# A five-layer fp32 image network on one core: the loads of the big weight matrices issued from GpSimd instead of SyncE

## The chip, the core and the metric

The kernel runs on one core of one Trainium2 chip. Such a core has TensorE (PE; its weight loads are shown apart as PEld), VectorE (DVE), ScalarE (ACT), GpSimd (POOL) and SyncE (SP), which work in parallel and wait for each other by semaphores, and 16 DMA engines that move data between the device's memory (HBM) and the core's own memory (SBUF). A DMA is issued by one of the engines; each issuing engine has a queue of its own. The metric is the time in device microseconds. The median of 3 runs of the kernel before is 748.66 us (748.53 to 748.69).

## The reference

The image x has 16 channels and 64 x 64 pixels. Four layers follow each other; the second and the fourth are the same function with other weights.

```
x = L0(x, style)                  # statistics of x and style under a 13 x 13 Gaussian; style's mean and deviation put on x
x = L1(x, weights of L1)          # attention over patches, attention over windows, their sum added to x
x = L2(x, w1, b1, w2, b2)         # conv 3x3, relu, conv 3x3, added to x
x = L3(x, weights of L3)          # as L1

def L1(x, ...):                                     # PD = 1024, WD = 16384
    fl = ln(patches(x));  pw = attn(fl, Wqk_p)      # Wqk_p 1024 x 2048
    pv = heads(fl @ Wv_p)                           # 1024 x 1024
    pf = merge(pw @ pv + dwconv(pv)) @ Wout_p       # 1024 x 1024
    ww = attn(ln(pooled(x)), Wqk_w)                 # 1024 x 2048
    wv = heads(ln(windows(x)) @ Wv_w)               # Wv_w 16384 x 1024: 67 MB
    wf = merge(off_diagonal(ww) @ wv + dwconv(wv)) @ Wout_w     # Wout_w 1024 x 16384: 67 MB
    return x + rearranged(diagonal(ww) * pf + wf)
```

All is float32. The weights of the two attention layers are 319 MB together, and each is used once.

## The kernel before

**Slots and halves.** The weights are cut into *slots* of 128 partitions x 2048 numbers (1 MB). An attention layer (`L` = 0 and 1 in the code) uses 152 slots in a fixed order: 8 of `Wqk_p`, 4 of `Wv_p`, 8 of `Wqk_w`, 4 of `Wout_p`, 64 of `Wv_w`, 64 of `Wout_w`. After the last product of a slot TensorE adds one to `slots_used`; `used(L, s)` is the count at which `s` slots of layer `L` have been used.

**Where they land.** `ring` holds 16 slots, a *turn*, in two halves of 8 slots (8,192 KB, 64 KB on each partition). `extra` holds 4 slots (4,096 KB, 32 KB on each partition) and is loaded twice a layer: with the first 4 slots, and with the 4 of `Wout_p`. The first two halves of a layer are slots 4 to 19. Then come 8 turns: four for `Wv_w` and four for `Wout_w`. The first half of the first turn is loaded in two quarters of 4 slots. The very last half of layer 1 comes in six pieces (`last`, 3,072 to 256 KB).

**Who issues.** SyncE issues every DMA of the kernel, in one program from top to bottom (lines 246 to 307), so in one queue: the images and constants, for each layer `load_end` (into `extra`) and `load_half` (into `ring`), then the pieces and the stores. Before a load it waits until `slots_used` says that the place is free. Every landing adds 16 to a semaphore: `extra_landed`, `half_landed[b]` for the halves, `last_landed[n]` for the pieces. At the start of layer 1 `load_end(1, 0)` follows the last half of layer 0 with no wait of its own.

**Who consumes.** TensorE waits in `first_there` for the first loads and in `half_there` for the halves, by a count that it works out from the layer and the turn. L403, L412, L420 and L468 are the products of the first 24 slots, L484 those of `Wv_w` and L511 those of `Wout_w`; L555 the last pieces. Between the layers stands a chain of small steps on TensorE, VectorE and ScalarE: the last group of `Wout_w` is added to the image, two convolutions (L533 to L538), then mean and variance (L380 to L394), then L403 of layer 1.

**GpSimd** fills constants and zeros at the start and then does two multiplications a layer (L686 and L688), in `_(pool)`; it issues no DMA.

Of the kernel before, what the change touches and what calls it, by code (L numbers as in the profile page):

```python
# [33 lines left out]
SLOT = 2048  # L34
QUARTER = 4
HALF = 8
TURN = 2 * HALF
# [12 lines left out]
S_VW = S_OUTP + N_OUTP  # L50
S_OUTW = S_VW + N_VW
PER_LAYER = S_OUTW + N_OUTW
TURNS = N_VW // TURN
GROUP = PD // P
N_HALVES = (TURN + N_VW + N_OUTW) // HALF
# [5 lines left out]
def piece_at(n):  # L61

    at = sum(4 * (c1 - c0) * (h1 - h0) for c0, c1, h0, h1 in LAST_PIECES[:n])
    c0, c1, h0, h1 = LAST_PIECES[n]
    return at, at + 4 * (c1 - c0) * (h1 - h0)
# [52 lines left out]
def build(nc, images, blurs, const, const_low, window_gains, small, l2w, ends, halves, last, out, windows_last):  # L118
    with ExitStack() as ctx:
        def sb(name, *shape):  # L120
            return ctx.enter_context(nc.sbuf_tensor(name, list(shape), F32))

        def sem(name):
            return ctx.enter_context(nc.semaphore(name))


        ring = sb("ring", P, TURN * SLOT)
# [46 lines left out]
        def a3(i, n):  # L174
            return area[i][:, :].rearrange("p (a b) -> p a b", b=n)
# [3 lines left out]
        gains_landed, small_landed = sem("gains_landed"), sem("small_landed")  # L179
        extra_landed = sem("extra_landed")  # L180
        half_landed = [sem(f"half_landed{b}") for b in range(2)]
        slots_used = sem("slots_used")
        last_landed = [sem(f"last_landed{n}") for n in range(len(LAST_PIECES))]
        wide_ready, narrow_ready, wide_copied = sem("wide_ready"), sem("narrow_ready"), sem("wide_copied")
# [47 lines left out]
        def used(L, s):  # L232

            return L * PER_LAYER + s
# [10 lines left out]
        @block.sync  # L245
        def _(sp):
            sp.dma_start(l0_in[:, :, :], images).then_inc(images_landed, 16)
            sp.dma_start(cst[:, 0:C_WIDE], blurs).then_inc(blurs_landed, 16)

            def load_end(L, n):  # L250
                sp.dma_start(extra[:, :], ends[2 * L + n]).then_inc(extra_landed, 16)

            def load_small():
                sp.dma_start(area[0][:, :], window_gains).then_inc(gains_landed, 16)
                sp.dma_start(area[1][0:2 * N_SMALL, 0:P], small).then_inc(small_landed, 16)
                sp.dma_start(cst[:, C_WIDE:C_LOW], const).then_inc(const_landed, 16)
                sp.dma_start(cst[0:LOW, C_LOW:], const_low).then_inc(const_landed, 16)
                sp.dma_start(l2[:, :], l2w).then_inc(l2_landed, 16)

            def load_half(L, t, b, lo=0, hi=HALF):  # L260

                sp.dma_start(ring[:, (b * HALF + lo) * SLOT:(b * HALF + hi) * SLOT],
                             halves[t * 2 + (L * N_HALVES + 2 + b)][:, lo * SLOT:hi * SLOT]).then_inc(half_landed[b], 16)

            for L in range(2):
                load_end(L, 0)
                if L == 0:
                    load_small()
                if L:
                    sp.wait_ge(slots_used, used(L, -HALF))  # L270
                load_half(L, -1, 0)
                if L:
                    sp.wait_ge(slots_used, used(L, 0))
                else:
                    sp.wait_ge(image_turned, 1)
                load_half(L, -1, 1)
                sp.wait_ge(slots_used, used(L, QUARTER))
                load_end(L, 1)

                sp.wait_ge(slots_used, used(L, 2 * QUARTER))  # L280
                load_half(L, 0, 0, 0, QUARTER)
                sp.wait_ge(slots_used, used(L, 3 * QUARTER))
                load_half(L, 0, 0, QUARTER, HALF)
                sp.wait_ge(slots_used, used(L, 5 * QUARTER))
                load_half(L, 0, 1)
                with sp.Fori(1, 2 * TURNS - L) as t:
                    for b in range(2):
                        sp.wait_ge(slots_used, t * TURN + (used(L, S_VW) + b * HALF - HALF))
                        load_half(L, t, b)

            t = 2 * TURNS - 1
            sp.wait_ge(slots_used, used(1, S_VW) + t * TURN - HALF)
            load_half(1, t, 0)
            for n, landed in enumerate(last_landed):
                lo, hi = piece_at(n)
                sp.wait_ge(slots_used, used(1, S_VW) + t * TURN - HALF + (hi + SLOT - 1) // SLOT)
                sp.dma_start(ring[:, HALF * SLOT + lo:HALF * SLOT + hi], last[:, lo:hi]).then_inc(landed, 16)

            sp.wait_ge(rows_copied, 2)
            for wy in range(2):  # L300
                sp.dma_start(out[wy], out_rows[wy * WIN:wy * WIN + LAST, :]).then_inc(rows_stored, 16)
            sp.wait_ge(wide_copied, 1)
            sp.dma_start(windows_last[:, 0:WIDE], area[5][:, 0:WIDE]).then_inc(rows_stored, 16)
            sp.wait_ge(last_copied, 1)
            sp.dma_start(windows_last[:, WIDE:BANK], area[5][:, WIDE:BANK]).then_inc(last_stored, 16)
            sp.wait_ge(last_stored, 16)
            sp.wait_ge(rows_stored, 16 * 3)
# [3 lines left out]
        def _(pe):  # L311
# [5 lines left out]

            def half_there(L, t, b):

                fills = (N_HALVES // 2 + 1, N_HALVES // 2)[b]  # L320
                before = 1 if t is None else (3, 2)[b]
                pe.wait_ge(half_landed[b], (0 if t is None else t) * 16 + 16 * (L * fills + before))

            def first_there(L, s):
                if s in (0, S_VW - QUARTER):
                    pe.wait_ge(extra_landed, 16 * (2 * L + (2 if s else 1)))
                elif s in (QUARTER, QUARTER + HALF):
                    half_there(L, None, s // HALF)
# [48 lines left out]
            with pe.Fori(0, 2) as L:  # L377
# [74 lines left out]
                for h in range(HEADS):  # L452
                    b, h2, hh, a = h % 2, h // 2, h // 4, h % 4 // 2
# [22 lines left out]
                with pe.Fori(0, TURNS) as i:  # L476
                    for k in range(TURN):
                        if k % HALF == 0:
                            pe.wait_ge(staged, i * 2 + (2 * TURNS * L + k // 8 + 1))
                            half_there(L, i, k // HALF)  # L480
                        w = slot_of(S_VW + k).rearrange("p (j n) -> p j n", j=4)
                        for j in range(4):
                            at = k % 8 * 8 + j // 2 * 4
                            m = mm(bank[0][32 * j:32 * j + 4, :], stage[:, k // 8, at:at + 4], w[:, j], start=False, stop=False)  # L484
                        m.then_inc(slots_used, 1)
# [17 lines left out]
                def group(L, i, g):  # L503
                    for h in range(GROUP):
                        if h == 0 and g == 0:
                            pe.wait_ge(wf_ready, L + 1)
                        if h == 0:
                            half_there(L, i + TURNS, g)
                        w = slot_of(S_OUTW + g * GROUP + h).rearrange("p (j n) -> p j n", j=4)
                        for j in range(4):  # L510
                            m = mm(bank[6 + g][32 * j:32 * j + 32, :], wf_t[:, h, :], w[:, j],  # L511
                                   start=(h == 0), stop=(h == GROUP - 1))
                        m.then_inc(slots_used, 1)
                    return m
# [155 lines left out]
        def _(pool):  # L670
# [8 lines left out]
            for L in range(2):  # L679
# [7 lines left out]
                pool.wait_ge(centered, 2 * L + 2)  # L687
                g.tensor_tensor(a3(7, NWIN), a3(2, NWIN), vv[:, V_WNG:V_WNG + P].unsqueeze(2).to_broadcast([P, P, NWIN]), ALU.mult).then_inc(gained_w, 1)  # L688


        @block.vector
        def _(dve):
# [313 lines left out]
```

## Time and profile before

| | us |
|---|---|
| median of 3 runs | 748.66 |
| the profiled execution | 748.7 |
| its span, first to last instruction | 747.0 |
| TensorE busy | 433.9 |
| VectorE busy | 90.8 |
| GpSimd busy | 9.3 |
| share of the 16 DMA engines' time taken by the bulk queue's packets | 99.5% |

The profile's page gives the busy time of each engine, the DMA queues (packets, MB, share of the 16 engines' span), the chain of work that ended last, and the DMA issues with the median time from issue to landing. In the chain each piece has its start, its length and what it was; a DMA's piece ends with its landing. In a table by stretches each engine has its busy time and, in brackets, its number of instructions; at the end stand the granted clock of TensorE as a share of full speed, the share of the DMA engines and what they moved in GB/s. In a timeline of an engine each row has a start, a length, the line, the tiles out<-in and a count; in square brackets stands how long the engine had been idle and what ended that. SPq is SyncE's own sequencer, which issues the DMAs; L is a line of the kernel before.

### The profile page before, as it was taken

To read this page: it belongs to the slowest core of one execution; us is meant where nothing else is said; L and a number is where in the kernel's file an instruction comes from. 1 tells how busy PE (TensorE), PEld (TensorE's weight loads), DVE (VectorE), ACT (ScalarE), POOL (GpSimd) and SP (SyncE) were. 2 spreads that over 40 slices of the span, in tenths; PEclk is the share of its full clock that TensorE was granted. 3 is DMA by queue.
4 is the path that set the end of the run, shared out by engine and by line. 5 is a ranking of instruction groups with operands and counts; after the bars stand their busy time and mean duration, and the time that the engine had idled before them with its cause. 6 is when DMAs were issued, how large, how long until landed. Compare 5 with 4: busy or idle time off the path is not lost.

```text
span 747.0 us, 6899 instructions
## 1 busy us (share of the span) xinstructions
PE 433.9 (58%) x3011; PEld 130.4 (17%) x3011; DVE 90.8 (12%) x254; ACT 38.3 (5%) x80; POOL 9.3 (1%) x21
## 2 busy tenths in 40 slices
PE   6598934444446544545577988544544464455458
PEld 5233200000001111111122332000000021111113
DVE  3766100000002000000005171000000020000000
ACT  2111100000000000000001010000000000000000
POOL 2100000000000000000001000000000000000000
PEclk9599966776677677677687999777777787777779
DMA  9999999999999999999999999999999999999998
GB/s 393 436 406 424 464 411 435 446 432 428 435 446 415 432 440 449 418 428 446 419 437 435 425 427 440 446 425 428 442 446 421 425 446 428 435 432 446 421 416 342
DMA packets 7924, 320.51 MB, mean 429 GB/s; under 512 B 1049, under 2 KB 1585, under 8 KB 2153
## 3 DMA queue, kind: packets, MB, share of 16 engines
q1 hardware_dynamic: 7913, 320.35, 99.5%
q8 instruction: 8, 0.13, 0.1%
q14 instruction: 3, 0.02, 0.0%
HBM read 319.86 MB, written 0.49 MB: 429 GB/s over the span
## 4 chain that ended last, share of the span: by engine, by line
DMA 64%; PE 31%; DVE 3%; ACT 1%; issue 1%; SPq 0%; DVEq 0%; ACTq 0%
DMA ring<-halves 60%; PE bank L484 10%; PE bank L511 9%; PE bank L403 4%; DMA ring<-last 4%; PE bank L420 2%; PE bank L412 2%; PE bank L535 1%; PE bank L388 1%; PE bank L334 1%; PE bank L316 0%; DMA cst<-blurs 0%; DVE ring L718 0%; PE bank L380 0%; PE bank L339 0%
## 5 line engine op out<-in xcount | busy, mean ns | idle before, releaser
L484 PE MATMUL bank<-ring,stage 128*4 128x512 f32 x1024 | 141.7, 715 | 145.3 <-DMA ring<-halves 145.3
L511 PE MATMUL bank<-ring,wf_t 128*32 128x512 f32 x960 | 138.9, 744 | 124.5 <-DMA ring<-halves 124.5
L484 PEld LDWEIGHTS bank<-ring,stage 128*4 128x4 f32 x1024 | 27.0, 97 | 259.7 <-DMA ring<-halves 159.2
L511 PEld LDWEIGHTS bank<-ring,wf_t 128*32 128x32 f32 x960 | 34.0, 133 | 219.1 <-DMA ring<-halves 119.1
L931 DVE TENSOR_TENSOR image<-bank,image 128x32 f32 (+1 forms) x30 | 5.1, 193 | 275.9 <-PE bank L316 275.9
L896 DVE COPY wv_t<-bank 128x32 f32<-128x32 f32 x2 | 0.4, 192 | 291.7 <-PE bank L316 291.7
L316 PE MATMUL bank<-ident,area 128*128 128x128 f32 (+1 forms) x117 | 18.3, 284 | 12.2 <-ACT area L652 11.1
L652 ACT COPY area<-bank 128x512 f32<-128x512 f32 x15 | 8.8, 585 | 279.5 <-PE bank L511 279.5
L403 PE MATMUL bank<-extra,area 128*64 128x512 f32 x64 | 17.5, 710 | 3.3 <-DVE area L805 3.3
L468 PE MATMUL bank<-extra,area 128*64 128x512 f32 x64 | 17.6, 712 | 2.0 <-DVE area L870 2.0
L316 PEld LDWEIGHTS bank<-ident,area 128*128 128x128 f32 (+1 forms) x117 | 12.5, 141 | 31.7 <-ACT area L652 23.8
L640 ACT COPY stage<-area 128x64 f32 x16 | 3.9, 242 | 222.2 <-PE bank L484 208.9
L420 PE MATMUL bank<-ring,pooled_n 128*32 128x512 f32 x128 | 14.6, 595 | 0.0
L846 DVE SCALAR_TENSOR_TENSOR conv_p<-v_pad,vec,conv_p 128x636 f32<-128x636 f32 x16 | 14.1, 880 | 0.4
L403 PE MATMUL bank<-ring,area 128*64 128x512 f32 x64 | 14.1, 592 | 0.0
L412 PE MATMUL bank<-ring,area 128*64 128x512 f32 x64 | 14.1, 592 | 0.0
L555 PE MATMUL bank<-ring,wf_t 128*32 128x384 f32 (+1 forms) x128 | 7.7, 381 | 0.2 <-DMA ring<-last 0.2
L403 PEld LDWEIGHTS bank<-extra,area 128*64 128x64 f32 x64 | 5.3, 165 | 14.1 <-issue 14.1
L468 PEld LDWEIGHTS bank<-extra,area 128*64 128x64 f32 x64 | 5.4, 160 | 12.7 <-issue 12.7
L686 POOL TENSOR_TENSOR area<-area,vec 128x512 f32<-128x512 f32 x2 | 2.1, 1041 | 393.5 <-DVE area L780 393.5
L388 PE MATMUL bank<-area,ones 128*128 128x512 f32 x4 | 4.2, 1141 | 4.3 <-ACT area L606 4.3
L334 PE MATMUL bank<-cst,ring 128*128 128x128 f32 x16 | 3.8, 431 | 4.9 <-DMA cst<-blurs 4.9
(202 smaller groups left out, 208.8 us busy)
## 6 DMA issues: line engine op xcount, KB each, us to landing
extra<-ends SPq DMA_DIRECT2D x4, 4096.0 KB, 17.6
ring<-halves SPq DMA_DIRECT2D x4, 4096.0 KB, 21.9
ring<-last SPq DMA_DIRECT2D x1, 3072.0 KB, 21.4
ring<-last SPq DMA_DIRECT2D x2, 1536.0 KB, 24.8
ring<-last SPq DMA_DIRECT2D x1, 1024.0 KB, 27.8
ring<-last SPq DMA_DIRECT2D x1, 768.0 KB, 28.8
ring<-halves SPq DMA_DIRECT2D x33, 29.5
ring<-images SPq DMA_DIRECT2D x1, 512.0 KB, 3.7
```

The source lines that it names most:

```text
L316: return mm(dst, src, ident[0:rows, 0:rows], start=True, stop=True, is_transpose=True)
L334: m = mm(bank[pair // 4][:, pair % 4 * P:pair % 4 * P + P], l0_in[:, 2 * pair:2 * pair + 2, :].rearrange("p c x -> p (c x)"), cc("blur_y") ...
L388: mm(bank[0][:, :], ones, area[1][:, :], start=True, stop=True).then_inc(var_sums, 1)
L403: m = mm(bank[4 + m2][b * 64:b * 64 + 64, :], fl[:, s - S_QKP, :], w[:, m2, b], start=(s == S_QKP), stop=(s == S_VP - 1))
L412: m = mm(bank[6][b * 64:b * 64 + 64, :], fl[:, kt, :], w[:, t, b], start=(kt == 0), stop=(kt == KT - 1))
L420: m = mm(bank[7][32 * j:32 * j + 32, :], pooled_n[:, s - S_QKW, :], w[:, j * BANK:(j + 1) * BANK], start=(s == S_QKW), stop=(s == S_OUTP - 1))
L468: m = mm(bank[4][f * 64:f * 64 + 64, :], a3(8, TOK)[:, h, :], w[:, t, f], start=(h == 0), stop=(h == HEADS - 1))
L484: m = mm(bank[0][32 * j:32 * j + 4, :], stage[:, k // 8, at:at + 4], w[:, j], start=False, stop=False)
L511: m = mm(bank[6 + g][32 * j:32 * j + 32, :], wf_t[:, h, :], w[:, j], start=(h == 0), stop=(h == GROUP - 1))
L555: m = mm(dst, wf_t[:, h, :], w[:, h - h0, j], start=(h == 0 and c0 == 0), stop=(h == HEADS - 1))
L652: sc.copy(area[4 + g][:, :], bank[6 + g][:, :]).then_inc(group_copied, 1)
L846: then(v.scalar_tensor_tensor(conv_p[:, 0:159, 0:4], src, wt, conv_p[:, 0:159, 0:4], ALU.mult, ALU.add))
```

## The change

Loads of the turns and of the last pieces are issued by GpSimd, in the same order, with the same conditions on `slots_used` and of the same sizes. They have semaphores of their own (`turn_landed`), and TensorE's `half_there` waits for these by new counts. GpSimd issues layer 0's after its two multiplications of that layer, and those of layer 1 after the two of layer 1. SyncE keeps the images and constants, the two loads into `extra` and the first two halves of each layer, and the stores. Since the turns no longer stand ahead of them in SyncE's program, the wait for `used(1, -HALF)` (8 slots of layer 0 still to be used) now stands ahead of `load_end(1, 0)` too, where it stood only ahead of the half behind it. The memory that holds descriptors for GpSimd's queue goes from 256 to 1024 bytes a partition.

```diff
--- before.py
+++ after.py
@@ -179,6 +179,7 @@
         gains_landed, small_landed = sem("gains_landed"), sem("small_landed")
         extra_landed = sem("extra_landed")
         half_landed = [sem(f"half_landed{b}") for b in range(2)]
+        turn_landed = [sem(f"turn_landed{b}") for b in range(2)]
         slots_used = sem("slots_used")
         last_landed = [sem(f"last_landed{n}") for n in range(len(LAST_PIECES))]
         wide_ready, narrow_ready, wide_copied = sem("wide_ready"), sem("narrow_ready"), sem("wide_copied")
@@ -257,44 +258,20 @@
                 sp.dma_start(cst[0:LOW, C_LOW:], const_low).then_inc(const_landed, 16)
                 sp.dma_start(l2[:, :], l2w).then_inc(l2_landed, 16)
 
-            def load_half(L, t, b, lo=0, hi=HALF):
-
-                sp.dma_start(ring[:, (b * HALF + lo) * SLOT:(b * HALF + hi) * SLOT],
-                             halves[t * 2 + (L * N_HALVES + 2 + b)][:, lo * SLOT:hi * SLOT]).then_inc(half_landed[b], 16)
-
             for L in range(2):
+                if L:
+                    sp.wait_ge(slots_used, used(1, -HALF))
                 load_end(L, 0)
                 if L == 0:
                     load_small()
-                if L:
-                    sp.wait_ge(slots_used, used(L, -HALF))
-                load_half(L, -1, 0)
+                sp.dma_start(ring[:, 0:HALF * SLOT], halves[L * N_HALVES]).then_inc(half_landed[0], 16)
                 if L:
                     sp.wait_ge(slots_used, used(L, 0))
                 else:
                     sp.wait_ge(image_turned, 1)
-                load_half(L, -1, 1)
+                sp.dma_start(ring[:, HALF * SLOT:TURN * SLOT], halves[L * N_HALVES + 1]).then_inc(half_landed[1], 16)
                 sp.wait_ge(slots_used, used(L, QUARTER))
                 load_end(L, 1)
-
-                sp.wait_ge(slots_used, used(L, 2 * QUARTER))
-                load_half(L, 0, 0, 0, QUARTER)
-                sp.wait_ge(slots_used, used(L, 3 * QUARTER))
-                load_half(L, 0, 0, QUARTER, HALF)
-                sp.wait_ge(slots_used, used(L, 5 * QUARTER))
-                load_half(L, 0, 1)
-                with sp.Fori(1, 2 * TURNS - L) as t:
-                    for b in range(2):
-                        sp.wait_ge(slots_used, t * TURN + (used(L, S_VW) + b * HALF - HALF))
-                        load_half(L, t, b)
-
-            t = 2 * TURNS - 1
-            sp.wait_ge(slots_used, used(1, S_VW) + t * TURN - HALF)
-            load_half(1, t, 0)
-            for n, landed in enumerate(last_landed):
-                lo, hi = piece_at(n)
-                sp.wait_ge(slots_used, used(1, S_VW) + t * TURN - HALF + (hi + SLOT - 1) // SLOT)
-                sp.dma_start(ring[:, HALF * SLOT + lo:HALF * SLOT + hi], last[:, lo:hi]).then_inc(landed, 16)
 
             sp.wait_ge(rows_copied, 2)
             for wy in range(2):
@@ -317,9 +294,10 @@
 
             def half_there(L, t, b):
 
-                fills = (N_HALVES // 2 + 1, N_HALVES // 2)[b]
-                before = 1 if t is None else (3, 2)[b]
-                pe.wait_ge(half_landed[b], (0 if t is None else t) * 16 + 16 * (L * fills + before))
+                if t is None:
+                    pe.wait_ge(half_landed[b], 16 * (L + 1))
+                else:
+                    pe.wait_ge(turn_landed[b], t * 16 + 16 * (L * (2 * TURNS + 1 - b) + 2 - b))
 
             def first_there(L, s):
                 if s in (0, S_VW - QUARTER):
@@ -686,6 +664,29 @@
                 g.tensor_tensor(a3(8, TOK), a3(0, TOK), vv[:, V_PNG:V_PNG + 8].unsqueeze(2).to_broadcast([P, 8, TOK]), ALU.mult).then_inc(gained, 1)
                 pool.wait_ge(centered, 2 * L + 2)
                 g.tensor_tensor(a3(7, NWIN), a3(2, NWIN), vv[:, V_WNG:V_WNG + P].unsqueeze(2).to_broadcast([P, P, NWIN]), ALU.mult).then_inc(gained_w, 1)
+
+                def load_turn(t, b, lo=0, hi=HALF):
+                    pool.dma_start(ring[:, (b * HALF + lo) * SLOT:(b * HALF + hi) * SLOT],
+                                   halves[t * 2 + (L * N_HALVES + 2 + b)][:, lo * SLOT:hi * SLOT]).then_inc(turn_landed[b], 16)
+
+                pool.wait_ge(slots_used, used(L, 2 * QUARTER))
+                load_turn(0, 0, 0, QUARTER)
+                pool.wait_ge(slots_used, used(L, 3 * QUARTER))
+                load_turn(0, 0, QUARTER, HALF)
+                pool.wait_ge(slots_used, used(L, 5 * QUARTER))
+                load_turn(0, 1)
+                with pool.Fori(1, 2 * TURNS - L) as t:
+                    for b in range(2):
+                        pool.wait_ge(slots_used, t * TURN + (used(L, S_VW) + b * HALF - HALF))
+                        load_turn(t, b)
+
+            t = 2 * TURNS - 1
+            pool.wait_ge(slots_used, used(1, S_VW) + t * TURN - HALF)
+            load_turn(t, 0)
+            for n, landed in enumerate(last_landed):
+                lo, hi = piece_at(n)
+                pool.wait_ge(slots_used, used(1, S_VW) + t * TURN - HALF + (hi + SLOT - 1) // SLOT)
+                pool.dma_start(ring[:, HALF * SLOT + lo:HALF * SLOT + hi], last[:, lo:hi]).then_inc(landed, 16)
 
 
         @block.vector
@@ -964,7 +965,7 @@
     def arr(name):
         return np.ascontiguousarray(inputs[name])
 
-    nc = bacc.Bacc("TRN2", target_bir_lowering=False, num_devices=1, dynamic_dma_scratch_size=256)
+    nc = bacc.Bacc("TRN2", target_bir_lowering=False, num_devices=1, dynamic_dma_scratch_size=1024)
     arrays = {}
 
     def dram(name, a):
```

SyncE's queue between the layers, from the loop of layer 0's turns to layer 1's first quarters, before (`ends` are the loads into `extra`, `halves` those into `ring`; 16384 numbers a partition are a half, 8192 a quarter or a load into `extra`):

```order
L262 ISA [waits slots_used]
L262 DMA ring<-halves 128x16384
L286 REGISTER_ALU
L286 COMPARE_AND_BRANCH
L251 DMA extra<-ends 128x8192
L262 DMA ring<-halves 128x16384 [waits slots_used] x2
L251 DMA extra<-ends 128x8192 [waits slots_used]
L262 DMA ring<-halves 128x8192 [waits slots_used] x2
```

SyncE's queue now, from layer 0's second half to the stores; the row with x2 is layer 0's second load into `extra` and layer 1's first, each with a wait:

```order
L272 DMA ring<-halves 128x16384 [waits image_turned]
L252 DMA extra<-ends 128x8192 [waits slots_used] x2
L267 DMA ring<-halves 128x16384
L272 DMA ring<-halves 128x16384 [waits slots_used]
L252 DMA extra<-ends 128x8192 [waits slots_used]
L278 DMA out<-extra 28x1024 [waits rows_copied]
```

The loop of the turns has gone from this queue; layer 1's first load into `extra` waits for the count that the half behind it waited for.

GpSimd's queue before, from the last fill with zeros to its end:

```order
L677 MEMSET conv_w 128x72
L686 TENSOR_TENSOR area8<-area0,vec 128x512 [waits centered,vec_copied]
L688 TENSOR_TENSOR area7<-area2,vec 128x512 [waits centered]
L686 TENSOR_TENSOR area8<-area0,vec 128x512 [waits wv_ready,centered,vec_copied]
L688 TENSOR_TENSOR area7<-area2,vec 128x512 [waits centered]
L119 UNCONDITIONAL_BRANCH
```

GpSimd's queue now, from the loop of layer 0's turns to the first loads of layer 1's:

```order
L669 ISA [waits slots_used]
L669 DMA ring<-halves 128x16384
L678 REGISTER_ALU
L678 COMPARE_AND_BRANCH
L664 TENSOR_TENSOR area8<-area0,vec 128x512 [waits wv_ready,centered,vec_copied]
L666 TENSOR_TENSOR area7<-area2,vec 128x512 [waits centered]
L669 DMA ring<-halves 128x8192 [waits slots_used] x2
L669 DMA ring<-halves 128x16384 [waits slots_used]
```

The loads have moved in here, and the two multiplications of layer 1 stand behind all turns of layer 0.

## Rows read from the trace of the kernel before

**Rows 1.** The page: span, busy time of the engines, DMA queues.
```profile
span 747.0 us, 6899 instructions
PE 433.9 (58%) x3011; PEld 130.4 (17%) x3011; DVE 90.8 (12%) x254; ACT 38.3 (5%) x80; POOL 9.3 (1%) x21
...
q1 hardware_dynamic: 7913, 320.35, 99.5%
q8 instruction: 8, 0.13, 0.1%
```

**Rows 2.** The page: the chain that ended last, by line.
```profile
DMA ring<-halves 60%; PE bank L484 10%; PE bank L511 9%; PE bank L403 4%; DMA ring<-last 4%; PE bank L420 2%; PE bank L412 2%; PE bank L535 1%; PE bank L388 1%; PE bank L334 1%; PE bank L316 0%; DMA cst<-blurs 0%; DVE ring L718 0%; PE bank L380 0%; PE bank L339 0%
```

**Rows 3.** Stretches: four turns; before and at the layers' boundary; layer 1's turns.
```profile
core 0: us, PE busy (x) PEld busy (x) DVE busy (x) ACT busy (x) POOL busy (x), PEclk, DMA share, GB/s
104.90:259.70 154.80, 77.83 (x533) 16.36 (x533) 4.53 (x20) 2.39 (x7) 0.00 (x0) 0.71 1.00 434
347.00:386.00 39.00, 20.37 (x140) 5.69 (x140) 0.69 (x4) 1.19 (x3) 0.00 (x0) 0.74 1.02 440
386.00:410.00 24.00, 17.99 (x56) 6.27 (x58) 9.92 (x23) 2.44 (x5) 2.13 (x2) 0.85 0.98 423
474.00:706.00 232.00, 114.63 (x803) 26.58 (x797) 6.20 (x30) 4.73 (x11) 0.00 (x0) 0.74 1.00 434
```

**Rows 4.** The chain in order of time, layer 0's stream: start, length, what.
```profile
104.87 9.29 PE bank L484 x64
...
114.33 29.20 DMA ring<-halves
...
143.58 8.72 PE bank L484 x64
...
259.68 8.72 PE bank L511 x64
...
346.51 29.24 DMA ring<-halves
```

**Rows 5.** Timeline of SyncE's issues from 340 to 475 us.
```profile
347.05 0.34 SPq L251 DMA_DIRECT2D extra<-ends  x1
366.27 18.55 SPq L262 DMA_DIRECT2D ring<-halves  x2
418.41 0.33 SPq L251 DMA_DIRECT2D extra<-ends  x1
```

**Rows 6.** DMA issues at 347, 366, 384 and 418 us, microseconds to landing last.
```profile
extra<-ends SPq DMA_DIRECT2D x1, 4096.0 KB, 38.4
...
ring<-halves SPq DMA_DIRECT2D x1, 38.5
...
ring<-halves SPq DMA_DIRECT2D x1, 39.9
...
extra<-ends SPq DMA_DIRECT2D x1, 4096.0 KB, 15.7
```

**Rows 7.** Timeline of TensorE, first 24 slots: layer 0, then layer 1.
```profile
104.87 1.89 PE L484 MATMUL bank<-ring,stage 128*4 128x512 f32 x8 [12.31 <-DMA ring<-halves]
...
409.51 8.86 PE L403 MATMUL bank<-extra,area 128*64 128x512 f32 x32 [1.67 <-DVE area L805]
...
446.65 8.78 PE L468 MATMUL bank<-extra,area 128*64 128x512 f32 x32 [1.02 <-DVE area L870]
...
472.98 2.74 PE L484 MATMUL bank<-ring,stage 128*4 128x512 f32 x12 [9.15 <-DMA ring<-halves]
```

**Rows 8.** SyncE's first stores; three single transfers, microseconds to landing last.
```profile
740.88 0.78 SPq L301 DMA_DIRECT2D out<-extra  x2
...
ring<-images SPq DMA_DIRECT2D x1, 512.0 KB, 3.7
...
ring<-last SPq DMA_DIRECT2D x1, 256.0 KB, 29.1
...
windows_last<-area SPq DMA_DIRECT2D x1, 64.0 KB, 1.6
```

## The prediction

> **What bounds the kernel now.** I read the page's head and queues first [rows 1], then the chain that ended last [rows 2], the stretches [rows 3], the chain in order of time [rows 4], and last the single loads at the two places where the change alters their order [rows 5 to 7].
>
> TensorE is busy 58% of the 747.0 us span; the one bulk queue, q1, keeps the 16 DMA engines busy for 99.5% of it and moves 320.35 MB [rows 1]. The chain gives 60% to DMAs that write `ring` [rows 2]. In the stream TensorE starts on every second half at 104.87, 143.58 and so on, and at 259.68 us: four turns in 154.8 us, 38.70 us a turn [rows 4]. A turn is 2 x 8.389 MB, so the queue runs at 433.5 GB/s, and one half takes 19.35 us. It does so in both layers alike: 434 GB/s in the stretch that holds the four turns [rows 3]. 320.35 MB at that rate is 739 us of the 747.0. So time can only change in three ways: the rate of the stream, a moment in which no load is queued, or the end behind the last piece.
>
> How deep is the queue? A half that is issued at 114.33 lands 29.20 us later [rows 4]; its own transfer takes 19.35 us, so it stood in line for 9.85 us. At every step of the stream the issuer has that much time in hand. At the boundary between the layers it is less, and that decides this prediction.
>
> **The change part by part.**
>
> *The stream.* 32 halves (268.4 MB: 16 in layer 0, and in layer 1 15 whole ones and one in six pieces) move from SyncE's queue to GpSimd's. SyncE's issue costs 0.33 us each [rows 5]. How long GpSimd needs for one no row shows; up to 9.85 us of it would be hidden in the stream [rows 4]. GpSimd is busy for 9.3 us in the whole span [rows 1], all of it outside the stream, and its two multiplications of layer 1 stand behind an issue whose condition was met at 346.51, long before their input is there. What the issue costs: 0, and its cover is the waiting in line.
>
> *The rate.* No row shows a bulk load on GpSimd's queue. The bytes, the partitions and the row of 64 KB per partition are the same, and the same 16 engines move them, so I take the 433.5 GB/s of [rows 4]: 0 us. Bounds: the slowest and the fastest of the nearby stretches of bulk loading, 423 and 440 GB/s [rows 3]. 268.4 MB take 618.4 us at 434, 634.5 at 423 and 610.0 at 440: from -8.4 to +16.1 us. I stay near zero since the 434 come from the rows that hold these very loads; 423 and 440 are from the mixture at the boundary.
>
> *The boundary between the layers.* Before, everything is one line: the last half of layer 0 is issued at 346.51 and lands at 375.75 [rows 4], the load into `extra` is issued at 347.05 right behind it [rows 5], lands 38.4 us later, at 385.45, the first half of layer 1 is issued at 366.27 and lands at 404.8, and the next, issued at about 384.5, lands at 424.4 [rows 5, 6]. The second load into `extra` is issued at 418.41 and lands at 434.1 [rows 5, 6]: in line behind the one before, with 6.0 us in hand. Since 434.1 less 424.4 is 9.7 us, the 4,194 KB of it moved at full rate, with no gap.
>
> Now SyncE's line has no halves of the stream in it, and the first load into `extra` waits for the same count as the half behind it, that is until 366.27. At that time the last half of layer 0 still has 375.75 - 366.27 = 9.5 us to go, and it sits in the *other* queue. Two queues now share the engines. No byte is added, so the engines lose nothing by this; but the half that TensorE waits for lands later, by some d, and with it all that follows in a fixed chain: L511's last group, the convolutions, the statistics, L403 at 409.51 [rows 7], and its fourth slot, which releases the second load into `extra`.
>
> When does d cost time? That load needs its start-up and 9.7 us. The start-up lies between 1.4 us (the last store: 64 KB in 1.6 us, of which 0.15 us is transfer) and 2.5 us (the images: 512 KB in 3.7 us, of which 1.2 us is transfer) [rows 8]; I take 1.4, which is from an idle queue late in the run, as here. To land at 434.1 it must be issued by 423.0, so d may be 4.6 us (3.5 with the larger start-up). Beyond that the engines stand still, microsecond for microsecond.
>
> How large is d? The new load's rows begin about 1 us after its issue; the half then has 8.5 us left, on each engine 3.5 rows of 2.42 us (19.35 us / 8 rows). A row of `extra` is half as long, 1.21 us. If an engine takes rows of the two queues in turn, 3 or 4 short rows come in between: d is 3.6 to 4.8 us, 4.2 in the middle. If it divides its bytes evenly, d is 8.5 us. If it finishes what it has begun, d is 0. The trace has no row with two bulk queues, so this is not settled by it; beside q1 the engines saw only a few small packets of instructions, 0.13 MB in q8 [rows 1]. I take turns by rows as the middle: d = 4.2, under the 4.6 that are free. **Cost 0**, bounds 0 and 1.3 us (d = 4.8 with 2.5 us of start-up).
>
> The Trainium skill ("DMA: Bandwidth & Descriptors", Queues, rings and completion order) says that each engine goes round its queues and drains a whole packet, typically 9 to 17 descriptors, before it switches. A half gives each engine 8 rows and a completion entry, so by that rule the half under way would finish first: d would be 0 and the sum the same as mine, with more in hand. No run here shows it.
>
> *Behind the boundary* the same delay meets larger reserves. GpSimd's first quarters of layer 1 go beside the second load into `extra`, which at worst takes twice its 9.7 us and lands by 443.8; L468, which reads it, starts at 446.65, later by the same d [rows 7]. The second half of the turn is late for TensorE by 9.15 us there, and it waits for the DMA [rows 7], so 4.2 us more before it costs nothing. In layer 0 the same crossing can delay L468 by a microsecond, against 12.31 us for which TensorE then waits [rows 7]. Cost 0.
>
> *The end.* Six pieces go to GpSimd's queue, with 20 us of loads ahead of them. The two stores of 112 KB are issued at 740.88 [rows 8], before the last pieces land (256 KB, 29.1 us after their issue [rows 8]). Before, they stood in line behind them; now their own queue lets them pass. 224 KB are 0.53 us, and the 192 KB store that follows 0.45 us. The pieces, on which TensorE, the copy and the last store wait, land later by that: 0 to 1.0 us, I take **+0.5**, the first two stores alone.
>
> *Sum.* The profiled execution took 748.7 us, 1.7 more than its span, and is within 0.1 of the median. 748.7 + 0 (rate) + 0 (boundary) + 0.5 (end) = **749.2 us**. A measurement of this kernel can tell about 0.2%, 1.5 us, from no change.
>
> **The rivals.**
>
> *A: the boundary starves (slower).* The engines divide bytes evenly. d is 8.5 us, 3.9 more than is free, or 5.0 with the larger start-up. The place is the second load into `extra`, it decides from d = 4.6 us on, and it gives 748.7 + 0.5 + 3.9 = 753.1, up to 754.2. For it: the margin under turns by rows is only 0.4 us. Against it: rows are long, and an engine has to change between them for this.
>
> *B: the software queue streams more slowly.* By the lower bound 765.3; each per cent of the rate in between is 6.2 us. For it: no row excludes it. Against it: the data path is the same and the entries are few and long.
>
> *C: it streams faster.* By the upper bound 740.8; a gain over 1.5 us needs 0.33% more, above 435 GB/s. For it: 440 GB/s stand in one stretch [rows 3]. Against it: 434 in both long stretches looks like a ceiling of what moves the bytes, which a queue doesn't lift. The Trainium skill ("DMA: Bandwidth & Descriptors", Anatomy of one DMA) fits loads from GpSimd with 2.0 us and 436 GB/s; that rate would make each half 0.11 us shorter, an estimate of -3.5 us for 32, so 745.7. No run here shows it.
>
> *D: the software queue doesn't hold two loads at a time*, so that start-up and completion are exposed at each: 32 x 1.4 to 2.5 us [rows 8] is 45 to 80 us, 794 to 829. The change gives the descriptor memory 1,024 bytes a partition, 64 entries of 16 bytes, and a half needs 9 per engine, so seven fit. Unlikely.
>
> That nothing is moved can't be: the order shows the loads on GpSimd.
>
> **How the numbers follow.** Forecast 52% (748.7 to 751.0: 0 to 1.3 at the boundary, 0 to 1.0 at the end), A 20%, B 13%, C 12%, D 3%. Range 746.5 to 755: all of the forecast, all of A, the mild ends of B (under +1%) and of C (over -0.3%), together about 82%. Faster by over 0.2%: most of C, 9%. Within: 47 of the forecast's 52, 3 of C, 2 of B, 52%. Slower: A, D, the rest of B and the forecast's upper end, 39%.
>
> **What would show it.** The starts of L484 and L511 (now other line numbers) 38.70 us apart as before: the rate is the same; 38.3 or less is C, 39.1 or more is B. At the boundary: the last half of layer 0 lands some 4 us later than 375.75 and L403 starts about as much later than 409.51; if that is 8 us, the second load into `extra` lands late and GB/s dips there (A); if 0, the queues finish what they began. At the end the last pieces' landing to the span's end is as before, about 3 us, and the stores leave before them. I am wrong if the stream's rate moves at all, or if the boundary's delay passes 4.6 us.

## The result, and the profile after

| | us |
|---|---|
| before, median of 7 runs | 748.66 |
| changed, median of 7 runs | 752.75 (750.74 to 753.65) |
| ratio, with its 95% interval | 1.0047 (1.0037 to 1.0057) |
| profiled execution of the changed kernel | 750.74, span 749.0 |

The changed kernel is slower by 0.47%, some 3.5 us (its median by 4.1), and its runs scatter over 3 us where six of the seven of the kernel before lie within 0.2. The execution that was profiled is the fastest of the seven; a second profile, taken with the experiments, is of a run of 752.13 us, nearer to the median.

The head and the queues of the changed kernel's page (q0 is the new queue; as in [rows 1]):

```profile
span 749.0 us, 6897 instructions
PE 437.7 (58%) x3011; PEld 130.6 (17%) x3011; DVE 90.8 (12%) x254; ACT 38.3 (5%) x80; POOL 30.2 (4%) x60
...
q0 software_dynamic: 5552, 268.44, 82.9%
q1 hardware_dynamic: 2297, 51.91, 16.3%
q8 instruction: 8, 0.13, 0.1%
```

The bytes are where the change put them: 268.44 MB in the software queue. Its chain in order of time, as in [rows 4] (start, length, what), shows the stream of layer 1 and the last half of layer 0:

```profile
347.00 32.37 DMA ring<-halves
...
473.14 9.49 PE bank L462 x64
...
483.30 28.51 DMA ring<-halves
511.85 8.92 PE bank L462 x64
...
666.67 10.03 PE bank L489 x64
```

From 473.14 to 666.67 are five turns of 38.71 us, against 38.70 before. So the rate did not move. But the last half of layer 0 landed at 379.37, 3.6 us later than before (375.75). GpSimd's issue of it is this row of its timeline:

```profile
347.00 0.53 POOL L669 DMA_DIRECT2D ring<-halves  x1 [19.37 <-PE bank L489]
```

Its issues take 0.53 us each, the longest of them 0.72, and in the stream each is made before the load ahead of it has landed. What follows the late half is late by as much. SyncE's second load into `extra` of layer 1, as in [rows 5], and TensorE's first group of layer 1, as in [rows 7]:

```profile
421.90 0.33 SPq L252 DMA_DIRECT2D extra<-ends  x1
...
413.04 8.82 PE L381 MATMUL bank<-extra,area 128*64 128x512 f32 x32 [1.68 <-DVE area L806]
```

421.90 instead of 418.41, and 413.04 instead of 409.51. The stretch from 421 to 427 us, in which the engines wait for that load, in the kernel before, in the changed one and in its second profile (the last two numbers are the DMA share and GB/s):

```profile
421.00:427.00 6.00, 6.00 (x30) 2.01 (x28) 0.69 (x1) 0.59 (x1) 0.00 (x0) 1.00 0.96 415
...
421.00:427.00 6.00, 6.00 (x30) 2.01 (x28) 0.00 (x0) 0.00 (x0) 0.00 (x0) 1.00 0.81 317
...
421.00:427.00 6.00, 6.00 (x30) 2.08 (x28) 0.00 (x0) 0.00 (x0) 0.00 (x0) 1.00 0.73 268
```

Here the engines stand still: 0.81 and 0.73 of full, where the kernel before had 0.96. At the end SyncE's stores are issued at 740.99, as before, but the last piece lands later. From the chain and the timeline of the changed kernel:

```profile
715.64 30.18 DMA ring<-last
...
740.99 0.79 SPq L278 DMA_DIRECT2D out<-extra  x2
...
745.86 0.43 PE L533 MATMUL bank<-ring,wf_t 128*32 128x128 f32 x8 [0.26 <-DMA ring<-last]
...
746.68 0.36 SPq L282 DMA_DIRECT2D windows_last<-area  x1
```

In the kernel before the last store's row was:

```profile
745.04 0.36 SPq L305 DMA_DIRECT2D windows_last<-area  x1
```

The last piece lands at 745.82 (issue plus 30.18); before it was 744.2 (issue at 715.1 plus 29.1). The last store is issued at 746.68, where it was 745.04. Of the 2.0 us that this profile's span is longer, 1.6 stand here; the other 0.4 is the last store itself, which lands 2.0 us after its issue instead of 1.6 [rows 8].

### The profile page after: what moved, and what is told of

It is laid out like the page before. It is cut to its first block, busy times and chain, and to the rows that moved or that the text cites. A ratio compares the mean times of both kernels' runs of the same rounds, so it can differ in the third digit from the quotient of the medians.

```text
span 749.0 us, 6897 instructions
## 1 busy us (share of the span) xinstructions
PE 437.7 (58%) x3011; PEld 130.6 (17%) x3011; DVE 90.8 (12%) x254; ACT 38.3 (5%) x80; POOL 30.2 (4%) x60
## 3 DMA queue, kind: packets, MB, share of 16 engines
q0 software_dynamic: 5552, 268.44, 82.9%
## 4 chain that ended last, share of the span: by engine, by line
DMA 63%; PE 29%; issue 4%; DVE 3%; ACT 1%; POOL 0%; POOLq 0%; SPq 0%; DVEq 0%; ACTq 0%
DMA ring<-halves 58%; PE bank L462 10%; PE bank L489 9%; PE bank L381 4%; DMA ring<-last 4%; PE bank L390 2%; PE bank L513 1%; PE bank L366 1%; PE bank L312 1%; DMA cst<-blurs 0%; DVE ring L719 0%; PE bank L358 0%; PE bank L317 0%; PE bank L511 0%; PE bank L515 0%
## 5 line engine op out<-in xcount | busy, mean ns | idle before, releaser
L462 PE MATMUL bank<-ring,stage 128*4 128x512 f32 x1024 | 143.8, 724 | 139.7 <-DMA ring<-halves 139.7
L669 POOL DMA_DIRECT2D ring<-halves x33 | 17.8, 539 | 581.7 <-PE bank L462 305.9
L293 PEld LDWEIGHTS bank<-ident,area 128*128 128x128 f32 (+1 forms) x117 | 12.5, 141 | 31.8 <-ACT area L630 23.8
```

What stands on the lines that cost most here:

```text
L293: return mm(dst, src, ident[0:rows, 0:rows], start=True, stop=True, is_transpose=True)
L669: pool.dma_start(ring[:, (b * HALF + lo) * SLOT:(b * HALF + hi) * SLOT], halves[t * 2 + (L * N_HALVES + 2 + b)][:, lo * SLOT:hi * SLOT]).t ...
```

## The experiments

Theory 1: the boundary and the end cost, the software queue itself doesn't. Theory 2: the software queue streams unevenly. Theory 3: only the boundary costs, in some runs by much. The kernel before, in the same rounds, had 748.66 to 748.70 us.

**The split mirrored.** SyncE keeps the turns, the pieces and the stores; GpSimd gets the other loads:

```diff
+  GpSimd, layer 0:  wait used(0, QUARTER); load_end(0, 1)
+                    wait used(1, -HALF);   load_end(1, 0); first half of layer 1
+                    wait used(1, 0);       second half of layer 1
+  GpSimd, layer 1:  wait used(1, QUARTER); load_end(1, 1)
   SyncE:            turns, pieces, stores as in the kernel before
```

> The split mirrored: SyncE's hardware queue keeps the turns, the pieces and the stores; GpSimd issues the second load into extra of layer 0 and all first loads of layer 1. The boundary between the layers still has two queues, the stream and the end have the old one. Theory 1 (the cost is small at the boundary, the rest at the end, where the stores pass the last pieces): 749.0 us, at most 0.6 over the kernel before, with runs within 0.5 of each other. Theory 2 (the software queue streams unevenly): 748.9, no scatter. Theory 3 (the boundary starves in some runs, by up to 3 us): 750 to 753, with a scatter of 2 us or more.

Measured: 751.09 us (750.48 to 751.54), ratio 1.0030 (1.0019 to 1.0042). So the loss is there when the turns come from the hardware queue too. It is larger than theory 1 had it for the boundary, and the scatter is smaller than theory 3 had it.

**One software queue.** All loads from layer 0's second load into `extra` on are GpSimd's, in the old order, and `load_end(1, 0)` follows the last half of layer 0 with no wait:

```diff
   GpSimd:  ... load_turn(7, 1) of layer 0
+           load_end(1, 0)
+           wait used(1, -HALF); first half of layer 1
+           wait used(1, 0);     second half of layer 1
```

> All loads from layer 0's second load into extra on are in GpSimd's queue, in the order of the kernel before, so no two bulk queues meet at the boundary; the stores stay with SyncE. Theory 1: 749.2 to 750.2, the end alone. Theory 2: 751 to 753 with the scatter of the changed kernel. Theory 3: 749.2, no scatter.

Measured: 749.24 us (748.66 to 750.38), ratio 1.0007 (0.9998 to 1.0015). A software queue with more bytes in it than the changed kernel's is 3 us faster than that. Theory 2 falls.

**The stores behind the pieces.** The changed kernel with the row stores and the wide store issued by GpSimd after the pieces:

```diff
-  SyncE:   wait rows_copied; 2 row stores; wait wide_copied; wide store
+  GpSimd:  (behind the pieces) the same
```

> The changed kernel with the row stores and the wide store issued by GpSimd too, so that they stand in line behind the last pieces again; the boundary is as changed. Theory 1: 0.5 to 1.0 us less than the changed kernel in the same rounds, about 751.8. Theories 2 and 3: no less than the changed kernel, 752.5, and the same scatter.

Measured: 750.69 us (749.64 to 752.68), ratio 1.0027 (1.0017 to 1.0036).

**The changed kernel again.**

> The changed kernel as it is, for its scatter beside the others and a second profile. All theories: 750.7 to 753.7. Theory 1 finds most of the excess behind 724 us in the profile, theory 3 between 366 and 440 us, theory 2 as turns longer than 38.70 us.

Measured: 752.45 us (750.71 to 753.46), ratio 1.0043 (1.0029 to 1.0057). The stores behind the pieces gave 1.8 us on the medians, more than theory 1's 0.5 to 1.0, but both kernels scatter over 3 us and half of the runs with the stores behind lie below 750.7; better pairs follow. In both profiles the boundary shows how the scatter arises. The last group of layer 0 and the issue of the second load into `extra`, first in the changed kernel's first profile, then in that with the stores behind:

```profile
379.42 8.54 PE L489 MATMUL bank<-ring,wf_t 128*32 128x512 f32 x64 [11.74 <-DMA ring<-halves]
...
379.41 9.94 PE L484 MATMUL bank<-ring,wf_t 128*32 128x512 f32 x64 [12.05 <-DMA ring<-halves]
...
414.25 9.61 PE L376 MATMUL bank<-extra,area 128*64 128x512 f32 x32 [1.48 <-DVE area L806]
...
423.90 0.33 SPq L252 DMA_DIRECT2D extra<-ends  x1
```

The half landed at the same time in both. TensorE then took 9.94 instead of 8.54 us for the same group and 9.61 instead of 8.82 for the first four slots of layer 1, so the load was issued at 423.90 instead of 421.90. The two stretches with the last group, in the same order (the granted clock is the third number from the end):

```profile
379.40:389.40 10.00, 9.19 (x68) 2.53 (x68) 0.00 (x0) 0.59 (x1) 0.00 (x0) 0.85 1.06 455
...
379.40:389.40 10.00, 9.94 (x64) 2.34 (x64) 0.00 (x0) 0.00 (x0) 0.00 (x0) 0.71 1.04 449
```

The mean granted clock was 0.85 in one and 0.71 in the other, a mixture of the levels of 2.4 and 1.2 GHz. Before the group TensorE had waited 11.7 and 12.1 us for the half. So the chain from the half to the load is 42.5 us in one execution and 44.5 in another. In the second profile of the changed kernel the load was issued in between, at 423.00.

**Shorter rows.** If an engine takes rows of its two queues in turn, it is the length of the other queue's rows that makes the half late. The changed kernel with layer 1's first load into `extra` in four DMAs, one a slot:

```diff
-  load_end(1, 0): extra[:, 0:4 slots]                  # rows of 32 KB
+  load_end(1, 0): extra[:, slot k], for k in 0 to 3    # rows of 8 KB
```

> The changed kernel with layer 1's first load into extra cut into four of 1,024 KB, so that its rows are 8 KB (0.30 us) instead of 32 KB. If the engines take rows of the two queues in turn, the last half of layer 0 is late by 3 to 4 rows of 0.30 us: it lands at 376.6 to 377.0 instead of 379.4, the second load into extra is issued at about 419.5 to 421 instead of 422 to 424, and the boundary costs nothing: 750 to 750.7, some 2 us less than the changed kernel. If the engines divide bytes, the cut changes nothing: 379.4 and 752.5.

Measured: 749.54 us (749.03 to 750.43), ratio 1.0010 (1.0001 to 1.0019): some 3 us less than the changed kernel. Its chain, and the stretch at the boundary:

```profile
347.21 29.27 DMA ring<-halves
376.48 0.04 issue
...
421.00:427.00 6.00, 6.00 (x30) 2.00 (x28) 0.69 (x1) 0.59 (x1) 0.59 (x1) 1.00 0.96 415
```

The half lands at 376.5 and the engines are as busy as before, 0.96. Only this one load was cut, so the boundary was the main cost.

**Longer rows.** The changed kernel with layer 1's first two loads in the other order:

```diff
-  load_end(1, 0); first half of layer 1
+  first half of layer 1; load_end(1, 0)
```

> The changed kernel with the order of layer 1's first two loads on SyncE turned round: the half with rows of 64 KB first, then the load into extra. By rows in turn the last half of layer 0 now meets rows of 2.42 us and is late by 7 to 8.5 us: it lands at 382.9 to 384.2, the second load into extra is issued at about 426 to 428, the engines stand still for 4 to 6 us: 755 to 758. If the boundary has no part in the time, it is as the changed kernel, 752.5.

Measured: 755.87 us (754.98 to 756.73), ratio 1.0092 (1.0078 to 1.0105). Its chain and its stretch:

```profile
346.60 36.32 DMA ring<-halves
...
421.00:427.00 6.00, 6.00 (x26) 1.92 (x24) 0.00 (x0) 0.00 (x0) 0.00 (x0) 0.86 0.05 22
```

The half lands at 382.9 and for nearly 6 us nothing is loaded.

**All in one software queue, stores too.** The edit of the one software queue and that of the stores together.

> One software queue for all loads from layer 0's second load into extra on, and the row stores and the wide store behind the pieces in it. Neither two bulk queues at the boundary nor stores that pass the pieces are left, only the queue itself is software. Theory 1 (the boundary and the end are the whole cost): 748.7, within 0.3 of the kernel before. Rival (the software queue costs by itself): 749.2 or more, as with the stores left on SyncE.

Measured: 748.74 us (748.49 to 750.63), ratio 1.0001 (0.9992 to 1.0010). The software queue costs nothing that can be measured, and against the one software queue with the stores on SyncE (749.24) the passing of the stores is 0.5 us.

**Lateness alone, 4 slots.** The kernel before with one edit:

```diff
-  sp.wait_ge(slots_used, used(L, QUARTER))
+  sp.wait_ge(slots_used, used(L, 2 * QUARTER if L else QUARTER))
   load_end(L, 1)
```

> The kernel before, with one queue, in which layer 1's second load into extra is issued 4 slots later, at 425.3 instead of 418.4 us. This measures the time in hand by itself, with no software queue. If 4.6 us were in hand, as predicted, 6.9 us cost 2.3: 751.0. If the engines that run ahead are dry from 422.4 us on and a start-up of 1 to 1.5 us follows, each of them stands still for 3.5 to 4.5 us, and the slowest for about 2: 750.7 to 752.7.

Measured: 754.44 us (753.06 to 755.11), ratio 1.0073 (1.0059 to 1.0086), more than either account gave. In the profile the load went out later than assumed, and landed 12.5 us after its issue:

```profile
427.18 0.33 SPq L251 DMA_DIRECT2D extra<-ends  x1
...
extra<-ends SPq DMA_DIRECT2D x1, 4096.0 KB, 12.5
...
421.00:427.00 6.00, 6.00 (x32) 2.00 (x30) 0.00 (x0) 0.00 (x0) 0.00 (x0) 1.00 0.13 55
```

427.18 is 8.8 us later than 418.41, not 6.9, since the half before it was late too in this execution, at 377.5. The run shows what the prediction lacked. A load's landing semaphore counts its 16 engines one by one; these are the times in the traces at which the first and the last of them had finished, for the changed kernel in its first profile:

```
                                   before           changed          4 slots late
second half of layer 1             422.3 / 424.4    422.3 / 424.4    422.4 / 425.9
second load into extra, layer 1    432.0 / 434.1    434.6 / 435.3    438.8 / 439.7
last whole half of layer 1         722.3 / 724.5    723.8 / 724.7    729.2 / 730.0
```

In the kernel before the engines are 2 us apart for the whole stream, from the first whole half on (35.1 / 37.0): some are ahead, some behind, and TensorE always waits for the last. With 4 slots late the load reached all of them within 0.9 us, from 427.18 + 1.9 on (438.8 less 9.7 us of transfer, less the issue). So an engine that was done at 422.4 stood still for 6.7 us, and the last for 3.2 or more.

**Lateness alone, 2 slots.** The same edit with `QUARTER + 2`, by which the load goes out about when the changed kernel issues it.

> The kernel before, one hardware queue, layer 1's second load into extra issued 2 slots later, at 421.9 us, where the changed kernel issues it at the earliest. If what the boundary costs is only this lateness: the load reaches idle engines 1.9 us after its issue (as in the run with 4 slots), at 423.8; the engines that run ahead, dry from 422.4, lose 1.4 us and the slowest nothing there, but they lose the lead that covers a later fetch of code: 749.5 to 751, between the kernel before and the run with 4 slots. If two queues are needed for a loss: 748.7.

Measured: 750.75 us (749.78 to 752.04), ratio 1.0031 (1.0018 to 1.0044). One hardware queue, no passing stores, and 2.1 us are lost by the lateness of one load alone.

**Both causes out.** The changed kernel with the short rows and the stores behind the pieces.

> Both causes taken out of the changed kernel at once, with its two queues left: layer 1's first load into extra in rows of 8 KB, and the row stores and the wide store behind the pieces in GpSimd's queue. If boundary and end are the whole excess: 748.7 to 749.0, that is 0.6 less than with the short rows alone (749.5) and level with the kernel before. If two queues cost something by themselves: 749.5 or more.

Measured: 748.98 us (748.75 to 750.10), ratio 1.0004 (0.9995 to 1.0014). Level with the kernel before, with two queues and a software queue for the stream; the stores gave 0.56 us here.

**The passing alone.** The kernel before with the row stores and the wide store on GpSimd.

> The kernel before, with one hardware queue for all loads, but the row stores and the wide store issued by GpSimd, so that they can pass the last pieces. This prices the passing alone: 0.5 to 1.0 us, 749.2 to 749.7. If the passing costs nothing and the end of the changed kernel is late for another reason: 748.7.

Measured: 748.72 us (748.52 to 749.44), ratio 1.0002 (0.9993 to 1.0012). A miss: no 0.5 us. From the landing of the second piece to that of the last there are 8.67 us, as in the kernel before, so the stores did not hold the pieces up. GpSimd's issue of the two row stores takes longer than SyncE's 0.78 us [rows 8], by its timeline in this run:

```profile
741.07 1.20 POOL L687 DMA_DIRECT2D out<-extra  x2 [335.41 <-ACT extra L659]
```

That this kernel's engines are 2 us apart, so that those ahead could move the stores while the last one finishes the pieces, is not the reason: they are 2.1 and 2.3 us apart in the shorter rows and in the one software queue as well, and there the passing costs time. Whether it is the later issue or that the stores stand in the software queue was not separated. The price of the passing in the changed kernel rests on the two pairs above (0.50 and 0.56) and on the landings, below.

## Why the prediction was right, and where it was off

The measured 752.75 us lies in the stated range, 746.5 to 755, and outside the forecast's own span, 748.7 to 751.0. It is in the range because the times of rival A and the mild end of B were put into it; B fell, and A, at 20%, had the place right and the condition wrong. So the range held by luck as far as the forecast's sum goes. The prediction's own signs of being wrong, a rate that moves or a delay over 4.6 us, did not show either: the boundary starved without them.

*The rate (0 us).* Right. 38.71 us a turn instead of 38.70, and a kernel with nearly everything in one software queue is level with the kernel before (1.0001). Rivals B and C fall. The Trainium skill ("DMA: Bandwidth & Descriptors", Anatomy of one DMA) fits loads from GpSimd with 436 GB/s; the turns give 433.5 here by either queue. Rival D falls too: GpSimd's issues stand some 20 us apart, each before the load ahead of it has landed.

*The delay d.* Right in mechanism and nearly in size. Rows in turn were taken, 3 or 4 of 1.21 us; the half landed 3.6 us late, which is 3 rows. The two other row lengths confirm it. From the landing of the half ahead to that of this one there are 19.35 us when nothing interferes. In the traces the half ahead landed at 356.2 and the half at 376.5 with rows of 8 KB, 0.95 us more than that, 3 rows of 0.30; with rows of 64 KB at 356.3 and 382.9, 7.25 us more, 3 rows of 2.42. An even division of bytes (rival A's own mechanism) would have given about 8.5 in all three; with rows of 64 KB the two accounts lie near each other, and it is the shorter rows that part them. The rule of the Trainium skill that was weighed ("DMA: Bandwidth & Descriptors", Queues, rings and completion order), a whole packet, typically of 9 to 17 descriptors, before an engine changes queues, does not describe these loads: had the half's 8 rows been one packet, d would have been 0, and it was 3.6 us.

*The time in hand (4.6 us).* This is the step that failed. It was worked out from landings, and a landing is that of the last of 16 engines. For the last one it was nearly right: done at 424.4, a start-up of 1.9 us (taken: 1.4), so 4.1 us behind the issue at 418.41. For the leading engines, done at 422.3, it was 2.0. With d at 3.6 they stood still, as the 0.81 in the stretch shows, while the last lost next to nothing: the load landed 1.2 us later, but the quarter behind it, which started on the other queue meanwhile, was only 0.2 us late in the first profile. That profile is of the fastest run; in the second, with the load issued at 423.00, the quarter was 1.3 us late and the last whole half 1.6 (726.1).

*What standing still costs* was taken as microsecond for microsecond, and more than that was lost. The lead of an engine goes with it: after the boundary the 16 are 0.7 us apart instead of 2.2, and still 0.9 at the last whole half (table above). The page's q8 is a fetch of code; one falls into the stretch from 734.0 to 735.6 in the kernel before and in the changed one:

```profile
q1 hardware_dynamic: 63, 0.69, 103.3%
q8 instruction: 1, 0.02, 4.2%
...
q0 software_dynamic: 68, 0.65, 98.2%
q8 instruction: 1, 0.02, 4.2%
```

In the kernel before the second of the pieces landed 3.7 us after the first (735.5 and 731.8), its plain transfer; in the changed kernel 4.6 us after it (736.6 and 732.0). A fetch that an engine with a lead had covered now delayed the landing by 0.9 us, and the delay stayed to the last piece. The trace does not name the engine of a packet, so that it was this fetch is read from the times. All 13 profiles agree with it. In each a fetch of 1.0 to 1.1 us begins between the landings of the first and the second piece, and they fall into two groups by the time at which layer 1's second load into `extra` was issued:

```
issued            engines apart, last whole half   first to second piece   profiles
418.1 to 420.7    2.1 to 2.5                       3.7                     5: before, the passing alone, shorter rows, both causes out, one software queue
421.4 to 427.3    0.4 to 0.9                       4.4 to 4.9              8: the others
```

The time in hand of the leading engines puts the border at about 420.4, 422.3 less 1.9; the one software queue, at 420.65, is the only profile a little beyond it that kept its lead.

*The chain's length* had no term either. It was taken as fixed and varies by 2 us with the granted clock. In the kernel before this is hidden by the time in hand; once that is used up, it shows: in the two profiles of the changed kernel the load was issued 1.1 us apart, and the runs are 1.4 us apart. This fits the scatter of the changed kernel, of which half is gone with the short rows (749.0 to 750.4). It also fits that all loads in one software queue lost the lead in its profiled run of 749.72 us, 1 us above its median: the load was issued at 421.40 there.

*The end (+0.5 us).* Right: 0.50 and 0.56 in two pairs, which the runs' scatter only just sets apart from 0. The landings show it without that scatter: from the second piece to the last there are 9.1 to 9.5 us in the five profiles in which SyncE's stores can pass GpSimd's pieces, and 8.5 to 8.7 in the eight others.

*The sum.* Boundary: 752.45 to 752.75 less 749.54, about 3 us, where 0 was taken with a bound of 1.3 and rival A had 3.9. End: 0.5 us as predicted. Together 3.5 of the 3.5 to 4 us. The 749.2 is the time of the changed kernel when the boundary does not starve: 749.24 and 749.54 were measured with that taken away. Rival A's place and its kind of loss came true; its condition, d over 4.6 us, did not hold, and was not needed.

Nothing here beats the kernel before; the best variants are level with it, since its stream leaves the engines nothing to gain.

## What to carry to other kernels

Two queues with bulk loads shared the DMA engines row by row here, so what is queued second in the other one delays the load that is waited for, by some rows of the other's length: cut its rows short, or keep both loads in one queue in the order in which they are needed. Count the time in hand from the engine that runs dry first, not from the landing, and add the variation of the chain that releases the next load. Where the bytes set the time, a load that is late once costs more than the gap, because the engines' lead over the slowest is gone for whatever comes later.

## What was not expected of the hardware

The 16 DMA engines are some 2 us apart in a stream of large loads and keep the distance until a gap lines them up: in the changed kernel 422.3 to 424.4 for one load before, 434.6 to 435.3 after the gap. This is no slow drift. In the kernel before the distance is 1.9 us from the first whole half to 403 us, and it is the number of engines behind that grows, with the fetches of code: 5 of the 16 landed more than 0.9 us after the first ahead of the fetch at 240.6, 6 after it, and 7 after that at 267.0. Of foreign rows 3 got in ahead of a load that was under way on the engine that was last, for rows of 8, 32 and 64 KB alike; the first engine to finish let in 3 of 8 KB, and 2 of the longer ones (21.78 us from the first landing of one half to that of the next with 32 KB, 24.19 with 64 KB). The software queue moved 268 MB, most of it in 64 KB rows, at the rate of the hardware queue, with 0.53 us of GpSimd for an issue.
